# Bias rows by one transpose and a round trip through DRAM, and a new order of work in the first queries and between the two attentions of layer 0

## What was changed

Bias rows: the five widened columns, the five matmuls and the two copies go. One transpose turns all columns from `l1_v` to `l2_v` (TURNED of them) in step N of head 0, ScalarE copies the result to `colsT`, SyncE stores it to an internal DRAM tensor behind one weight block, and two blocks later loads the rows needed back, broadcast to 126 partitions.

Order: raw pieces 2 and 3 of the first key block are split before V(0, 2) instead of behind it. V of the fifth quad's turn is ahead by one head (`h < QH` instead of `quad == 0`). At head 15, W(13) and A(14) stand before K(16). A new step F does the first quarter (one of four chunks, three matmuls) of V(4, 1) before W(15); the rest of V(4, 1) follows LN, and K(17) comes behind it.

```diff
@@ -72,6 +72,7 @@
 
 
 NCOL = _layout()
+TURNED = COLS["l2_v"][0] + 1 - COLS["l1_v"][0]
 
 
 
@@ -91,23 +92,26 @@
         if h == H0 - 2:
             o.append(fill[0])
         if h == H0 - 1:
-            o.append(("K", n + 1) if more else fill[1])
-
-        ahead = j if quad == 0 else j - 1
+            o += [("W", n - 2), ("A", n - 1), ("K", n + 1)] if more else [fill[1]]
+
+        ahead = j if h < QH else j - 1
         if 0 <= ahead < KT and (quad + 1) % (H0 // QH):
             o.append(("V", quad + 1, ahead))
         if h < H0 - 2:
             o.append(("K", n + 2))
-        if h:
+        between = h == H0 - 1 and more
+        if h and not between:
             o.append(("A", n - 1))
         if h < H0 - 2:
             o.append(("Q", n + 2))
-        if h >= 2:
+        if h >= 2 and not between:
             o.append(("W", n - 2))
         if h == H0 - 1:
             o += [("T", n), ("W", n - 1), ("A", n)]
             if more:
-                o += [("W", n), ("LN", 1), ("K", n + 2), fill[1], ("N", 1), fill[2], ("Q", n + 1), ("Q", n + 2)]
+
+                o += [("F",) + fill[1][1:], ("W", n), ("LN", 1), fill[1], ("K", n + 2), ("N", 1), fill[2],
+                      ("Q", n + 1), ("Q", n + 2)]
             else:
                 o += [fill[2], ("W", n)]
     return o
@@ -122,7 +126,7 @@
     values = [f"V{g}" for g in range(NQUAD)] + ["l1v", "l2kv"]
 
     o = [("X",) + u for u in (pieces[0], pieces[1], ("V0", 0), ("V0", 1))]
-    after = {("K", 0): [("V0", 2), ("V0", 3)], ("V", 0, 2): pieces[2:QH],
+    after = {("K", 0): [("V0", 2), ("V0", 3)], ("N", 0): pieces[2:QH],
              ("Q", 0): [("V1", 0), ("V1", 1)], ("Q", 1): [("V1", 2), ("V1", 3)], ("R", 0): pieces[QH:LEAD + 2]}
     at = 0
     for w in work:
@@ -301,8 +305,10 @@
             qraw = l0("qraw", [P, QRING, PIECE])
             bias_k = Split(l0, "bias_k", [P, NHEAD])
 
-            wide = l0("wide", [P, C + 1, KW])
-
+            colsT = l0("colsT", [TURNED, P])
+
+
+        turned_cols = nc.dram_tensor("turned_cols", (TURNED, P), F32, kind="Internal").ap()
         late = keep
         k1 = Split(late, "k1", [P, C, KEYS1])
 
@@ -352,7 +358,8 @@
         setup, qcols_made, ident_zero, ident_made = sem("setup"), sem("qcols_made"), sem("ident_zero"), sem("ident_made")
         bias_k_high, bias_k_split = sem("bias_k_high"), sem("bias_k_split")
         mask_made, late_pads = sem("mask_made"), sem("late_pads")
-        wide_made, brow_done, brow_out = sem("wide_made"), sem("brow_done"), sem("brow_out")
+        cols_turned, colsT_out, colsT_stored, brow_loaded = (sem(n) for n in ("cols_turned", "colsT_out", "colsT_stored",
+                                                                             "brow_loaded"))
 
         proj_done, proj_high, proj_out = sem("proj_done"), sem("proj_high"), sem("proj_out")
         key0, v_row = sem("key0"), sem("v_row")
@@ -546,7 +553,18 @@
                 sp.dma_start(vrow[:, :], d["vrows"][0:1, :]).then_inc(vrow_loaded, 16)
                 load_query(2)
 
-                after = {PACED[0] + 2: lambda: load_row(0), PACED[0] + 5: lambda: load_row(1), PACED[0] + 6: lambda: load_row(2),
+                def store_columns():
+                    sp.wait_ge(colsT_out, 1)
+                    sp.dma_start(turned_cols[:, :], colsT[:, :]).then_inc(colsT_stored, 16)
+
+                def load_bias_rows():
+
+                    sp.wait_ge(colsT_stored, 16)
+                    for lo, row, n in ((0, 0, C), (D, TURNED - 1, 1)):
+                        src = turned_cols[row:row + n, :].rearrange("(o r) p -> o (r p)", o=1)
+                        sp.dma_start(brow[:, lo:lo + n * P], src.broadcast_to((KW, n * P))).then_inc(brow_loaded, 16)
+
+                after = {PACED.stop: store_columns, PACED.stop + 2: load_bias_rows, PACED[0] + 2: lambda: load_row(0), PACED[0] + 5: lambda: load_row(1), PACED[0] + 6: lambda: load_row(2),
                          AT["l1o"]: lambda: [load_row(3), load_row(4)], AT["m1up3"]: lambda: load_row(5),
                          AT["l2o"]: lambda: [load_row(6), load_row(7)]}
                 for i in range(PACED[0], len(LOADS)):
@@ -613,20 +631,25 @@
                     for i in range(n):
                         pe.matmul(to[:, 0:P], ident[:, :], ident[:, :], start=True, stop=True)
 
-                def tile_values(u, name, t):
-                    bank_turn(pe, u)
-                    for k in range(C):
+                def tile_values(u, name, t, chunks):
+                    if chunks[0] == 0:
+                        bank_turn(pe, u)
+                    for k in chunks:
                         if t == 0:
                             split_ready(pe, name, k)
                         mm = products(pe, unit_bank(u)[0:KW, :], key_tile(k, t), vpart(name, k * D, D), k == 0,
                                       k == C - 1)
-                    mm.then_inc(proj_done, 1)
+                    return mm
 
                 def V(quad, t):
-                    tile_values(("V", quad, t), f"V{quad}", t)
+                    begun = ("F", quad, t) in ORDER
+                    tile_values(("V", quad, t), f"V{quad}", t, range(1 if begun else 0, C)).then_inc(proj_done, 1)
+
+                def F(quad, t):
+                    tile_values(("V", quad, t), f"V{quad}", t, range(1))
 
                 def L1V(t):
-                    tile_values(("L1V", t), "l1v", t)
+                    tile_values(("L1V", t), "l1v", t, range(C)).then_inc(proj_done, 1)
 
                 def K(n):
                     quad, j = divmod(n, QH)
@@ -641,15 +664,10 @@
                                       c.at(slice(None), k, slice(0, SKB)), k == 0, k == C - 1)
                     mm.then_inc(proj_done, 1)
 
-                def bias_rows():
-                    pe.wait_ge(wide_made, C + 1)
-                    for i in range(C + 1):
-                        to = xbank[0:KW, i * P:(i + 1) * P] if i < C else obank[0:KW, 0:P]
-                        pe.matmul(to, wide[:, i, :], ident[:, :], start=True, stop=True).then_inc(brow_done, 1)
-
                 def N(a):
                     if a == 0:
-                        bias_rows()
+                        pe.wait_ge(cols_loaded, 16)
+                        pe.transpose(xbank[0:TURNED, 0:P], col("l1_v", 0, TURNED), ident[:, :]).then_inc(cols_turned, 1)
                     pe.wait_ge(ln_normed, a + 1)
                     turn(a, xn)
 
@@ -688,8 +706,6 @@
                         pe.wait_ge(v_row, quad + 1)
                     if n:
                         pe.wait_ge(o_out, n)
-                    else:
-                        pe.wait_ge(brow_out, 2)
                     for t in range(KT):
                         mm = pe.matmul(obank[:, j * SQ:(j + 1) * SQ], v[:, quad % 2, t, j * P:(j + 1) * P],
                                        pt[:, n % 2, t, :], start=(t == 0), stop=(t == KT - 1))
@@ -698,13 +714,15 @@
                 def W(n):
                     quad, j = divmod(n, QH)
                     pe.wait_ge(o_out, n + 1)
+                    if n == 0:
+                        pe.wait_ge(colsT_out, 1)
                     split_ready(pe, f"O{quad}", j)
                     products(pe, xbank[0:SQ, :], o.at(slice(None), n % 3), part(f"O{quad}", j, 0, D), n % H0 == 0,
                              n % H0 == H0 - 1).then_inc(w_done, 1)
 
                 pe.wait_ge(ident_made, 1)
                 busy(9, xbank)
-                do = {"V": V, "K": K, "N": N, "Q": Q, "S": S, "T": T, "A": A, "W": W, "L1V": L1V}
+                do = {"V": V, "F": F, "K": K, "N": N, "Q": Q, "S": S, "T": T, "A": A, "W": W, "L1V": L1V}
                 for step in ORDER:
                     if step[0] in do:
                         do[step[0]](*step[1:])
@@ -1043,6 +1061,9 @@
                         act.wait_ge(setup, 1)
                         act.wait_ge(qcols_made, QCOLS_STEPS)
                     turn_out(a, *scaled_norm(a))
+                    if a == 0:
+                        act.wait_ge(cols_turned, 1)
+                        nc.scalar.copy(colsT[:, :], xbank[0:TURNED, 0:P]).then_inc(colsT_out, 1)
 
                 def Q(n):
                     unit_done(act, ("Q", n))
@@ -1052,10 +1073,6 @@
                                          bias=qcols[:, n:n + 1]).then_inc(proj_high, 1)
                     if n + QRING < NHEAD:
                         act.dma_start(qraw[:, n % QRING, :], d["qw"][n + QRING]).then_inc(q_loaded[n % QRING], 16)
-                    if n == 1:
-                        act.wait_ge(brow_done, C + 1)
-                        nc.scalar.copy(brow[:, 0:D], xbank[0:KW, :]).then_inc(brow_out, 1)
-                        nc.scalar.copy(brow[:, D:D + P], obank[0:KW, 0:P]).then_inc(brow_out, 1)
 
                 def S(n):
                     act.wait_ge(max_done, n + 1)
@@ -1348,7 +1365,7 @@
                                                    o.high[:, n % 3, :], ALU.add, ALU.subtract).then_inc(o_out, 1)
 
                 def L1V(t):
```

(5 more changed lines are left out.)

## The program it belongs to

```python
# layer 0: x (112 x 512), context xf (375 x 512), H = 16 heads of K = 128
res = x
h = _layer_norm(x, ln1_scale, ln1_offset)
x = res + _cross_attention(h, xf_1, wq1, bq1, wk1, bk1, wv1, bv1, wo1, bo1, bias_k1, bias_v1)
res = x
h = _layer_norm(x, ln2_scale, ln2_offset)
x = res + _cross_attention(h, xf_2, wq2, bq2, wk2, bk2, wv2, bv2, wo2, bo2, bias_k2, bias_v2)
...
# inside _cross_attention
qh = (q_in @ wq + bq).reshape(b, q_len, H, K)
kh = (kv_in @ wk + bk).reshape(b, t, H, K)
vh = (kv_in @ wv + bv).reshape(b, t, H, K)
...
weights = jax.nn.softmax(logits, axis=-1)
...
# layer 1: kv_b holds the value bias that is added along the rows of v; layer 2: bv
kv = (h @ kv_w + kv_b).reshape(b, p + k_len, NH, DH, 2)
v = encoder_hidden_state @ Wv + bv
```

## Baseline

| what | before |
|---|---|
| time, median of 3 runs | 416.54 us (416.22 to 416.64) |
| span of the profiled execution, slowest core | 413.5 us (cores: 412.0 to 413.5) |
| granted TensorE clock, every core | 1.000 |
| TensorE matmul (PE) busy | 400.8 us, 97% |
| VectorE busy | 259.1 us, 63% |
| ScalarE busy | 235.8 us, 57% |
| GpSimd busy | 83.8 us, 20% |
| chain that ended last, PE's share | 87% |
| SyncE's DMA queue over the span | 57.98 MB, 43.8% of 16 engines |
| DMA queues from 0 to 90 us | 21.32 MB, mean 237 GB/s, q1 70.0% and q10 11.1% of 16 engines |
| blocks of 1 MB from 0 to 90 us, issue to landing | median 9.0 us |
| rows broadcast to 112 partitions (224 KB), issue to landing | median 11.9 us from 0 to 90 us |

### One profiled run, no edit

How to read it: one execution, slowest core, us unless ns; L and a number is a source line. 1 busy time by engine, 2 the same in 40 slices (tenths; PEclk the granted TensorE clock), 3 DMA queues, 4 the chain that set the end, 5 groups by cost and what they waited for, 6 DMA issues and landing times.

```text
span 413.5 us, 8844 instructions; the slowest of 8 cores (412.0 to 413.5 us)
## 1 busy us (share of the span) xinstructions
PE 400.8 (97%) x3282; PEld 345.7 (84%) x3282; DVE 259.1 (63%) x571; ACT 235.8 (57%) x569; POOL 83.8 (20%) x142
## 2 busy tenths in 40 slices
PE   8899999999998999999999999999999999999997
PEld 7778999999997889998989988987866988666595
DVE  3657676575677565665756665574595675697532
ACT  4565574564576355555554654673586765698510
POOL 1703342331334031331413232000100400000000
PEclk9999999999999999999999999999999999999999
DMA  7989998353362253344243235289760399800000
GB/s 188 219 270 245 232 319 308 128 193 121 143 224 112 104 174 128 137 151 150 78 154 127 101 104 204 59 281 288 266 205 3 125 305 279 278 2 4 0 2 24
DMA packets 15402, 66.52 MB, mean 161 GB/s; under 512 B 1736, under 2 KB 2824, under 8 KB 9088
## 3 DMA queue, kind: packets, MB, share of 16 engines
q1 hardware_dynamic: 10914, 57.98, 43.8%
q10 hardware_dynamic: 4446, 7.97, 6.4%
HBM read 65.72 MB, written 0.23 MB: 159 GB/s over the span
## 4 chain that ended last, share of the span: by engine, by line
PE 87%; DVE 4%; DMA 3%; ACT 3%; issue 1%; POOL 0%; ACTq 0%; DVEq 0%
PE bank_proj L255 11%; PE bank_proj L257 11%; PE bank_proj L256 11%; PE bank_proj L662 6%; PE bank_o L694 5%; PE bank_x L255 4%; PE bank_o L264 4%; PE bank_s L264 4%; PE bank_x L256 4%; PE bank_x L257 4%; PE bank_t L679 2%; PE bank_o L844 2%; PE bank_s L820 2%; DMA raw<-in_ctxT 2%; PE bank_proj L803 2%; PE bank_t L820 2%
## 5 line engine op out<-in xcount | busy, mean ns | idle before, releaser
L1267 DVE TENSOR_TENSOR piece_low<-raw,piece_high 128x512 fp32r<-128x512 f32 x100 | 71.5, 738 | 10.9 <-ACT piece_high L995 10.8
L1670 POOL TENSOR_SCALAR p<-p,rinv 112x376 f32<-112x376 f32 x32 | 39.2, 1226 | 162.3 <-DVE rinv L1367 162.3
L995 ACT CAST piece_high<-raw 128x512 fp32r<-128x512 f32 x100 | 59.5, 619 | 6.0 <-DMA raw<-in_block 3.7
L255 PE MATMUL bank_proj<-ctxT_high,piece_high 128*128 128x376 f32 (+1 forms) x144 | 48.8, 339 | 0.7 <-DVE ctxT_low L1373 0.4
L256 PE MATMUL bank_proj<-ctxT_low,piece_high 128*128 128x376 f32 (+1 forms) x144 | 48.3, 335 | 0.0
L257 PE MATMUL bank_proj<-ctxT_high,piece_low 128*128 128x376 f32 (+1 forms) x144 | 48.2, 335 | 0.0
L255 PE MATMUL bank_proj<-vblock_high,ctxT_high 128*126 128x512 f32 x108 | 43.3, 401 | 1.4 <-DVE vblock_low L1267 1.2
L257 PE MATMUL bank_proj<-vblock_high,ctxT_low 128*126 128x512 f32 x108 | 42.6, 395 | 0.0
L256 PE MATMUL bank_proj<-vblock_low,ctxT_high 128*126 128x512 f32 x108 | 42.5, 393 | 0.0
L1033 ACT ACTIVATE kT_high<-bank_proj,cols 128x375 fp32r<-128x375 f32 x32 | 18.3, 572 | 40.3 <-PE bank_proj L257 40.3
L1267 DVE TENSOR_TENSOR vblock_low<-raw,vblock_high 128x512 fp32r<-128x512 f32 x38 | 31.4, 831 | 12.6 <-ACT vblock_high L995 12.6
(11 more groups left out here) (258 smaller groups left out, 860.9 us busy)
## 6 DMA issues: line engine op xcount, KB each, us to landing
raw<-in_block SPq DMA_DIRECT2D x32, 1024.0 KB, 6.8
qraw<-in_qw ACTq DMA_DIRECT2D x29, 256.0 KB, 3.7
raw<-in_m0up SPq DMA_DIRECT2D x4, 1024.0 KB, 6.1
raw<-in_m1up SPq DMA_DIRECT2D x4, 1024.0 KB, 8.0
raw<-in_block SPq DMA_DIRECT2D x8, 256.0 KB, 4.4
row<-in_rows SPq DMA_DIRECT2D x8, 224.0 KB, 11.6
raw<-in_l1q SPq DMA_DIRECT2D x1, 1024.0 KB, 10.1
raw<-in_l1kl SPq DMA_DIRECT2D x1, 1024.0 KB, 7.0
```

Source lines behind the costliest of these rows:

```text
L255: pe.matmul(out, sh, mh, start=first, stop=False)
L995: nc.scalar.copy(split_piece(u)[0], raw_piece(u)).then_inc(w_high, 1)
L1267: nc.vector.tensor_tensor(low, raw_piece(u), high, ALU.subtract).then_inc(w_split, 1)
L1670: nc.gpsimd.tensor_scalar(p[:, n % 2, 0:SKB], p[:, n % 2, 0:SKB], rinv[:, n % 2:n % 2 + 1], None, ALU.mult).then_inc(p_normed, 1)
```

## Measured

Change in run time: -0.43%.

The changed kernel takes 414.88 us (median of 7 runs) where the kernel before took 416.54 us. The ratio is 0.9957 with a 95% interval of 0.9938 to 0.9976. One of the seven executions of each kernel had four cores at a lower clock (466.5 and 467.8 us); it is in the median and not in the ratio. So the change makes the kernel faster, by about 1.7 us where 2.9 us had been counted. In a second series on another chip it took 413.24 us against 415.47 us, ratio 0.9942 (0.9923 to 0.9961), 2.2 us less.

The account below looks back on a forecast made before the run. TensorE was taken to bound the kernel, its matmuls busy 97% of the span; savings of 0.95 + 0.5 + 0.4 + 0.7 + 0.35 = 2.9 us gave 413.7 us, 8 times in 10 between 412.9 and 415.0.

Parts of the forecast that it names:

- the front's term: First 40 us: bias rows off TensorE, 0.95 us, and the first scores' wait for VectorE gone, 0.5 us.
- the sum of 2.9 us: Whole kernel: 0.95 + 0.5 + 0.4 + 0.7 + 0.35 us saved, all counted on TensorE's path.
- Bias rows, 0.95 us expected: At 19.76 to 20.86 us: one transpose of about 0.15 us replaces 1.10 us of bias rows on TensorE.
- First scores, 0.5 us expected: First scores: their 0.51 us wait for VectorE's low part of the queries goes, as two splits run earlier.
- all on TensorE's path: Whole kernel: all 2.9 us saved were said to lie on the path of TensorE, which bounds the kernel.
- that TensorE hardly waits for: Weight stream: the added store and loads, about 0.3 MB, go on a stream said to hardly hold TensorE.
- small waits for splits in the first 40 us: First 40 us: some of the 2.9 us may be lost again to such waits; no size given.
- Between the attentions, 0.4 + 0.7 us expected: Ahead of W(14) the 0.39 us wait goes; ahead of W(15) step F fills 0.7 of 0.81 us.
- Head 16's transpose, 0.35 us expected: Transpose of head 16's weights: its 0.36 us wait for GpSimd goes, a value tile now standing before it.
- The strongest way to a slower kernel: SyncE's wait for the store and the broadcast load delay weights; TensorE waits about 4 us, 417.7 us; slower: 0.02.

## Review

### Why the prediction came out as it did

The forecast was faster, 413.7 us; measured was 414.88 us, inside the stated range and close to its upper end of 415.0 us. The direction and the removed waits hold. What failed is the size of the front's term, that is of what was taken out of the first 40 us.

**The main cause.** The kernel got faster because work and waits left TensorE's path: 0.99 us of bias rows, a wait of 0.51 us ahead of the first scores, 0.94 us between the attentions and 0.6 us behind them. With only the order between the attentions changed, the slowest core gained 1.5 us (ratio 0.9956). With only the front changed (bias rows and early splits) the median core gained 1.05 us and the slowest 0.25 us (ratio 0.9976, 0.9954 to 0.9998).

It gained less than the sum of 2.9 us because the first 40 us stand just behind the weight stream. The value weights of heads 4 to 7 (block V1) are first needed by V(1, 0), the first value tile of those heads. Before, one core of eight waited for them, 0.17 us. After, all eight wait 0.38 to 2.80 us, 0.4 us of it even where the block has landed, and on core 0, the slowest, a wait of 2.00 us for the landing is followed by the low clock. That is shown by the traces. How much of the missing 1.2 us this one landing costs is not shown. With the value weights taken from a block that had already landed, the kernel gained 2.6 us by its ratio (0.9937) and 3.1 us on the slowest core, but the changed kernel itself reached 0.9942 on another chip, and the intervals overlap (0.991 to 0.9964 and 0.9923 to 0.9961). And an earlier wait, for block V0 at 15 us, which the change doesn't touch, cost core 4 as much: it ended 0.1 us before the slowest. What the record does show is that the loss goes with the low clock: executions in which no core fell to a mean clock of 0.996 took 413.21 us in the first series and 412.45 us (median of seven) in the second, 3.3 and 3.0 us below the kernel before, which is the whole sum. (They may also be those with the shorter waits; the two aren't separated.)

**Bias rows, 0.95 us expected.** As work, right: TensorE is held 0.11 us instead of 1.10 us. On a core that then waits for V1's landing it is lost.

**First scores, 0.5 us expected.** The wait of 0.51 us went. But even with the weights at hand 0.37 to 0.41 us come back one step later, ahead of V(1, 0): the split of its weights stands behind the queries' halves on ScalarE and VectorE. Before, about 0.15 us were waited in that step. So the term was worth 0.51 + 0.15 - 0.37 = 0.29 us at best. With it the terms, as measured where no landing is waited for, add up to 0.99 + 0.29 + 0.94 + 0.6 = 2.8 us; the median core gained 2.7 us in the second series.

**The step that failed** is the sentence that the sum of 2.9 us is "all on TensorE's path", with the words that the stream is one "that TensorE hardly waits for". The forecast did allow that some of it may be lost again to small waits for splits in the first 40 us, but took nothing off for it: 0.5 us of the first scores came out as 0.29 us at best, and waits of up to 2.80 us are not small. Short waits were read as slack. They were not: before, V1 landed at 25.6 us at the latest on core 0, the split of its first piece ended about 1.4 us later, and V(1, 0) began at 27.14 us. Less work ahead of that point can give nothing where the block is late. The rows that say so were there: in the kernel before ScalarE casts V1 right behind its landing (on cores 2 and 6 it waits 0.42 and 0.23 us for it).

**What the late cores lose beside the wait.** On core 0 the wait of 2.00 us was followed by a granted clock of 0.57 from 28 to 32 us. The matmuls from 28.61 to 31.59 us stand 0.43 us apart instead of 0.23, seven steps, so 1.4 us more. The Trainium skill, page "TensorE: Matmul & The Clock Gate", section "Part 1: The HAM clock gate (the "warmup" mystery)", says that a gate passes half the pulses to an idle array, 1.2 instead of 2.4 GHz, with 426.7 ns from one matmul of 512 columns to the next at the low level; the 0.43 us here agree.

**Between the attentions, 0.4 + 0.7 us expected.** Measured 0.94 us, from the scores of head 15 to the turn of the norm. The first wait of 0.39 us is gone, and the three matmuls of step F took 0.6 of 0.81 us out of the second. **Head 16's transpose, 0.35 us expected:** its wait of 0.36 us is gone; from the turn of the norm to the end 0.6 us were won, and what the other 0.2 us are is open.

**The strongest way to a slower kernel** was the store and the loads holding up the stream, with 4 us of waits. They sit at 59 and 72 us, where no core waits on TensorE. The stream did set a limit, but in the first 40 us and by its landings, not by the bytes added.

**A repair that failed.** With the keys of head 2 projected ahead of V(1, 0), work that needs nothing of V1, the wait there went on all eight cores, but the kernel took 418.32 us, 2.9 us more than the kernel before. The next value tile then had to wait 1.28 to 4.59 us for its bank, which ScalarE emptied behind a cast of a block that landed later still.

### What to carry to other kernels

Before counting work taken out of a stage, read when the data of the next step lands, on every core: here a step that started 1.6 us after its landing, 0.2 us after its split, had no room to come earlier, although it did not wait. On several cores the slowest sets the time, so a gain that ends at a landing is worth what the latest core can use. And when a wait is filled by moving a step forward, follow the buffers it takes along: which later step then waits for this step's bank, and what stands ahead of the engine that empties it.

### What was not expected of the hardware

The clock falls after some waits and not after others of like length. On core 3 of the changed kernel a wait of 2.80 us left the granted clock at 1.00, while 1.69 us on core 4, 2.00 us on core 0 and 2.01 us on core 6 of the second series were followed by a low clock (0.57, 0.57 and 0.68), as were 1.80 us on a core of the kernel with only the order between the attentions changed (0.59). A wait of 1.41 us with only the front changed was not. With the keys of head 2 projected ahead of V(1, 0), waits of 3.78 to 4.59 us were followed by it on all five cores that had them, 2.64 us on one core and not 2.69 us on another. So a wait of 2 us costs 2 us or, with the clock behind it, 3.4 us; what decides between the two is not shown. The slowest of eight cores tends to be one with the clock down: in the second series the three executions that had such a core were the three slowest of ten.

The store of the turned columns and their load share one queue, and SyncE waits for the store's end in between. The Trainium skill, page "DMA: Bandwidth & Descriptors", section "Two DMAs through the same engine are not ordered", says that a transfer that reads bytes which an earlier one on the same queue writes can see the old ones. No run here shows it; no cost of the wait is seen here: the store is issued 13 us ahead of the load (59.01 and 72.38 us), and TensorE doesn't idle there.
